# The next pair's first EM round ahead of the last phi and g products

## The edit

The pair's first EM round (`gather`, `apply_w1`, `square_norms`, `next_bases` of round 0) and its second logits move from the slot of the pair to the end of the slot before it; there they stand between the last phi and g products of image a, ahead of and behind its `g_phi`. The rest of a's map (`apply_ww`, `apply_theta`) and the average of b's second norm move to the head of the next slot, as do the third result products of the odd images. The first gather gets a wait for the norm of the last round of the pair in front. ScalarE sums three of the four half images of the pair after next at the end of a slot, the stores change places, and in the last two slots the results go to banks 0 and 1 in turn. The semaphores of the last transposes become separate ones. No operation is added or removed in the full slots. The lists of ScalarE, VectorE and GpSimd are reordered throughout; of them the diff shows the places where the moved steps stand. TensorE's is shown whole.

```diff
--- before.py
+++ after.py
-        act_em = steps("act_em", ["ln0", "rsq0", "exp1", "zhi1", "ln1", "rsq1", "exp2", "zhi2", "zt0", "zt1", "ln2", "rsq2", "mt"])
+        act_em = steps("act_em", ["ln0", "rsq0", "exp1", "zhi1", "ln1", "rsq1", "exp2", "zhi2", "ln2", "rsq2", "zt0", "zt1", "mt"])
         pe_em = steps("pe_em", ["mass0", "v0", "u0", "n20", "mp0", "logits1", "mass1", "v1", "u1", "n21", "mp1", "logits2",
-                                "mass2", "v2", "zt0", "u2", "zt1", "n22", "mt"])
+                                "mass2", "v2", "u2", "n22"])
+        pe_zt = steps("pe_zt", ["zt0", "zt1"])
+        pe_mt = steps("pe_mt", ["mt"])
         pe_rec = steps("pe_rec", ["rec0", "rec1", "rec2", "rec3"])
...
                     store(t * PAIR - 4, 0, 0)
-                    store(t * PAIR - 4, 0, 1)
...
                     load(t + 2)
+                if lp:
+                    store(t * PAIR - 4, 0, 1)
                 if em:
...
+                if gn:
+                    rsqrt(g, 0)
+                if lp:
+                    finish(p, 1, t - 2, 1, 6 if em else 1)
                 if cv:
                     pg_hi(a, 3)
-                if lp and not gn:
-                    finish(p, 1, t - 2, 1, 6 if cv else 2)
-                if lp:
-                    finish(p, 1, t - 2, 2)
                 if lp and not cv:
-                    finish(p, 1, t - 2, 3, 2)
-                if cv:
-                    norm_x1(b, 1, 0)
+                    finish(p, 1, t - 2, 2, 0)
+                    finish(p, 1, t - 2, 3, 1)
+                if more:
+                    for k in range(PC - 1):
+                        sum_x(g + 1, k)
+                        sumsq_x(g + 1, k)
 
...
+                if em:
+                    soft_shift(t, 1)
+                if lp:
+                    uu_parts(a - 2)
+                if em:
+                    soft_prob(t, 1)
+                if lp:
+                    group_x1(p)
...
+                if lp:
+                    map_sum(a - 2, 0)
...
+                if gn:
+                    mean_mass(g, 0)
                 if cv:
                     pg_lo(a, 1)
+                if gn:
+                    mean_v(g, 0)
+                if cv:
+                    dve.wait_ge(*vec_x1(b, "x1_2"))
+                    stats_x1(1, 0, 1)
+                if gn:
+                    square_u(g, 0)
+                if cv:
                     pg_lo(a, 2)
+                    stats_x1(1, 1, 1)
+                if gn:
+                    normalise(g, 0)
+                if cv:
+                    pg_lo(a, 3)
+                if gn:
+                    next_bases(g, 0)
+                if first:
...
                     if i == 0:
                         pe.wait_ge(*hi(e, f"zhi{r}"))
+                        if r == 0 and exists(e - 1):
+
+                            pe.wait_ge(*vec_em(e - 1, "ny2"))
                     for tile in range(NT):
...
+                first = not em and gn
+                if first:
+                    average_x(g)
+                if lp:
+                    apply_ww(a - 2)
+                if lq:
+                    result(q, 1, 2, *((act_out(q, "out1"), 6) if em else (act_out(q, "out0"), 0)))
                 if cv:
 
                     pe.wait_ge(*act_em(t - 1, "mt"))
                     rebuild(a, 0, 0, None)
                     rebuild(a, 0, 1, None)
-                if em:
-                    apply_w1(t, 0)
-                if lp and cv:
-                    result(a - 2, 0, 0, act_out(q, "out3") if lq and em else None)
-                if em:
-                    square_norms(t, 0)
-                if cv and not em:
+                if lp:
+                    average_x1(p, act_out(q, "out2" if em else "out1") if lq else vec_gn2(a - 2, "grp"))
+                    apply_theta(a - 2, vec_gn2(p, "grp"))
+                if em:
+                    gather(t, 1)
+                if lq:
+                    result(q, 1, 3, *((vec_l1(a - 2, "af1"), 6) if em else (act_out(q, "out1"), 1)))
+                if cv:
+                    conv2(a, 0, vec_x1(a - 1, "x1_2") if exists(a - 1) else None)
+                if em:
+                    apply_w1(t, 1)
+                if cv:
                     rebuild(a, 0, 2, None)
                     rebuild(a, 0, 3, None)
-                if cv:
-                    if not em:
-                        pe.wait_ge(*act_out(q, "out3"))
-                    conv2(a, 0, vec_x1(a - 1, "x1_2") if exists(a - 1) else None)
+                if lp:
+                    result(a - 2, 0, 0, *((act_out(q, "out3") if lq else None, 6) if em else (act_out(q, "out2"), 0)))
+                if em:
+                    square_norms(t, 1)
+                if gn and not first:
+                    average_x(g)
+                if cv:
                     conv2(a, 1, vec_x1(a - 1, "x1_3") if exists(a - 1) else None)
                 if em:
-                    next_bases(t, 0)
-                if cv and em:
-                    rebuild(a, 0, 2, None)
-                    rebuild(a, 0, 3, None)
-                if em:
-                    round_logits(t, 1)
+                    next_bases(t, 1)
+                if lp:
+                    result(a - 2, 0, 1, *((act_out(a - 2, "out0"), 6) if em else (act_out(q, "out3"), 1)))
+                if em:
+                    round_logits(t, 2)
                 if cv:
                     conv2(a, 2, None)
-                if lp and cv:
-                    result(a - 2, 0, 1, act_out(a - 2, "out0"))
                 if lp:
 
                     phi_g(p, 1, 0, vec_cv(a, "rl2") if cv else None)
-                if em:
-                    gather(t, 1)
+                if cv:
+                    conv2(a, 3, None)
+                if lp:
+                    result(a - 2, 0, 2, *((act_out(a - 2, "out1"), 6) if em else (act_out(a - 2, "out0"), 0)))
+                if em:
+                    gather(t, 2)
                 if lp:
                     phi_g(p, 1, 1, vec_cv(a, "rl3") if cv else None)
                 if em:
-                    apply_w1(t, 1)
+                    apply_w1(t, 2)
                 if lp:
                     phi_g(p, 1, 2, None)
                 if em:
-                    square_norms(t, 1)
-                if gn:
-                    average_x(g)
-                if cv:
-                    conv2(a, 3, None)
-                if lp and cv:
-                    result(a - 2, 0, 2, act_out(a - 2, "out1"))
-                if em:
-                    next_bases(t, 1)
+                    square_norms(t, 2)
                 if lp:
                     phi_g(p, 1, 3, None)
-                if em:
-                    round_logits(t, 2)
+                    result(a - 2, 0, 3, *((act_out(a - 2, "out2"), 6) if em else (act_out(a - 2, "out1"), 1)))
                 if cv:
                     rebuild(b, 1, 0, vec_l1(p, "pl2") if lp else vec_cv(a, "rl2"))
-                if lp and cv and not em:
-                    result(a - 2, 0, 3, act_out(a - 2, "out2"))
-                if cv:
                     rebuild(b, 1, 1, vec_l1(p, "pl3") if lp else vec_cv(a, "rl3"))
-                if lp and cv and em:
-                    result(a - 2, 0, 3, act_out(a - 2, "out2"))
-                if lp and not cv:
-                    result(a - 2, 0, 2, act_out(a - 2, "out0"))
+                    average_x1(a, act_out(a - 2, "out3" if em else "out1") if lp else None)
                 if lp:
 
                     g_phi(p, vec_gn1(g, "grp") if gn else vec_l1(p - 1, "biasa"))
-                if lp and not cv:
-                    result(a - 2, 0, 3, act_out(a - 2, "out1"), 2)
-                if cv:
-                    average_x1(a, act_out(a - 2, "out3") if lp else None)
+                if cv:
+                    conv2(b, 0, vec_x1(a, "x1_2"))
                     rebuild(b, 1, 2, None)
                     rebuild(b, 1, 3, None)
-                    conv2(b, 0, vec_x1(a, "x1_2"))
-                if em:
-                    gather(t, 2)
                 if lp:
                     apply_ww(p)
                 if cv:
                     conv2(b, 1, vec_x1(a, "x1_3"))
                 if em:
                     transpose_z(t, 0, cv)
-                    apply_w1(t, 2)
                     transpose_z(t, 1, cv)
+                if gn:
+                    round_logits(g, 0)
+                if lp:
+                    apply_theta(p, vec_gn2(a, "grp") if cv else vec_l1(a - 2, "af1"))
                 if cv:
                     conv2(b, 2, None)
-                if lp:
-                    apply_theta(p, vec_gn2(a, "grp") if cv else act_out(p - 1, "out3"))
-                if em:
-                    square_norms(t, 2)
-                if cv:
                     conv2(b, 3, None)
-                if gn:
-                    round_logits(g, 0)
-                if lp:
-                    result(p, 1, 0, None)
-                if cv:
```

(144 more changed lines are left out.)

246 lines of the change are left out of this document (85 added, 161 removed).

## The program it belongs to

```python
# block 1: EM attention, m = mu at the start
x = einsum(conv1_w, x) + conv1_b
for _ in range(3):
    z = softmax(x_t @ m)                 # 1024 tokens x 32 bases
    m = l2norm(xf @ (z / (EPS + z.sum(tokens))))
out = batch_norm(conv2_w @ relu(m @ z.T))        # x = x + out
# block 2: non-local block
f = theta(x).T @ phi(x) / N
z = batch_norm(w_w @ (f @ g(x)).T + w_b) + x     # x = x + z
```

## Where the time went without the edit

| | before |
|---|---|
| median of 3 runs | 670.4 us |
| profiled execution, its time / its span | 667.26 / 665.5 us |
| TensorE busy | 536.5 us (81%) |
| VectorE busy | 511.6 us (77%) |
| ScalarE busy | 372.5 us (56%) |
| GpSimd busy | 158.2 us (24%) |
| mean granted TensorE clock | 0.943 |

### Its profile

The page is one execution under the profiler, slowest core; times in us unless marked ns, Lnnn a source line. Parts: engine busy times, 40 slices in busy tenths (PEclk is TensorE's granted clock), DMA queues, the critical chain, the costliest instruction groups (busy, mean ns, idle before and its releaser), DMA issues. The chain is left out here.

```text
span 665.5 us, 19373 instructions
## 1 busy us (share of the span) xinstructions
PE 536.5 (81%) x8202; PEld 381.2 (57%) x8202; DVE 511.6 (77%) x1369; ACT 372.5 (56%) x564; POOL 158.2 (24%) x99
## 2 busy tenths in 40 slices
PE   0254557687999799989998998989998999889876
PEld 0153545366576567656765666666765667545543
DVE  5657758868978887888789788978788878867642
ACT  4414726562777467764786378646865423555352
POOL 1500500160205220431134021602052200320220
PEclk9996658698999999999999899999999899999899
DMA  6660190175018800791059303960086004211022
GB/s 263 108 211 1 27 270 24 65 115 204 2 49 169 261 3 3 199 264 48 2 162 233 116 2 116 170 224 2 15 224 146 2 2 160 65 64 64 0 96 96
DMA packets 81270, 70.63 MB, mean 106 GB/s; under 512 B 68640, under 2 KB 68640, under 8 KB 81056
## 3 DMA queue, kind: packets, MB, share of 16 engines
q1 hardware_dynamic: 81184, 69.39, 38.2%
HBM read 35.83 MB, written 16.78 MB: 79 GB/s over the span
## 5 line engine op out<-in xcount | busy, mean ns | idle before, releaser
L410 POOL TENSOR_TENSOR x_l<-x,x_h 128x1024 f16<-128x1024 f32 x32 | 68.9, 2154 | 88.7 <-ACT x_h L537 87.4
L428 POOL TENSOR_TENSOR x_l<-xs,x_h 128x1024 f16<-128x1024 f32 (+1 forms) x32 | 69.0, 2169 | 77.1 <-ACT x_h L524 77.1
L529 ACT ACTIVATE x<-x,gshift,gscale 128x1024 f32<-128x1024 f32 x32 | 39.5, 1235 | 53.7 <-DVE gshift L863 53.7
L997 DVE SCALAR_TENSOR_TENSOR pg_l<-ps,pg_h 128x512 f16<-128x512 f32 x64 | 43.6, 682 | 29.3 <-ACT pg_h L477 29.3
L477 ACT ACTIVATE pg_h<-ps 128x512 f16<-128x512 f32 x64 | 37.6, 596 | 47.0 <-PE ps L1232 47.0
L1226 PE MATMUL ps<-wpg_h,x_h 128*128 128x256 f16 x256 | 60.4, 276 | 0.0
L1226 PE MATMUL ps<-wpg_l,x_h 128*128 128x256 f16 x256 | 60.3, 276 | 0.0
L1226 PE MATMUL ps<-x_h,a_h 128*128 128x512 f16 x128 | 48.9, 382 | 6.0 <-DVE a_h L1020 5.9
L404 POOL TENSOR_TENSOR rstd<-gv,minus_half 128x2 f32<-128x2 f32 x16 | 11.1, 696 | 166.7 <-DVE gv L827 166.7
L1226 PE MATMUL ps<-mp_h,x_h 128*128 128x32 f16 x768 | 42.2, 179 | 10.2 <-ACT x_h L524 8.9
L1226 PEld LDWEIGHTS ps<-mp_h,x_h 128*128 128x128 f16 x768 | 40.6, 97 | 15.3 <-ACT x_h L524 9.0
(11 more groups left out here) (228 smaller groups left out, 1518.3 us busy)
## 6 DMA issues: line engine op xcount, KB each, us to landing
image<-x_dram SPq DMA_DIRECT2D x16, 1024.0 KB, 7.2
xres<-x_dram SPq DMA_DIRECT2D x16, 1024.0 KB, 7.7
out_dram<-pack SPq DMA_DIRECT2D x16, 512.0 KB, 6.5
out_dram<-ob SPq DMA_DIRECT2D x16, 512.0 KB, 6.6
pack<-pack_dram SPq DMA_DIRECT2D x1, 1280.0 KB, 11.7
pack<-pack_dram SPq DMA_DIRECT2D x1, 939.0 KB, 4.7
xt_h<-x_h SPq DMA_TRANSPOSE x32, 4.1
xt_l<-x_l SPq DMA_TRANSPOSE x32, 3.4
```

The source lines that it names most:

```text
L410: nc.gpsimd.tensor_tensor(x1l[:, i, ct, :], x1[:, i, ct, :], x1h[:, i, ct, :], ALU.subtract).then_inc(pool_gn2.sem, 1)
L428: nc.gpsimd.tensor_tensor(xl[:, k, 0:n], xs[:, k, 0:n], xh[:, k, 0:n], ALU.subtract).then_inc(pool_gn1.sem, 1)
L529: nc.scalar.activation(x1[:, i, ct, :], x1[:, i, ct, :], ACT.Identity, bias=gshift2[:, ct:ct + 1], scale=gscale2[:, ct:ct + 1]).then_inc(a ...
L997: nc.vector.scalar_tensor_tensor(pl[:, 2 * j:2 * j + 2, :].rearrange("p t c -> p (t c)"), ps[:, 4 + j % 2, :], S_PHI / (S_XN * S_W), ph[:, ...
```

## On the chip

New time over old: 1.083, so slower.

The kernel after takes 724.5 us (median of 4 runs, 720.87 to 725.13) against 669.3 us for the kernel before beside it (665.56 to 670.51). The ratio is 1.083 with a 95% interval of 1.078 to 1.088: slower by 8%, above the predicted range.

What follows compares the result with a forecast made beforehand. TensorE was taken to set the pace, with its idle time to be won. Terms of -12 (waits closed), +3 (softmax), -3 (front) and 0 (end) summed to -12 us, from 670.4 to 658 us, range 643 to 675 us.

Steps and rivals of the forecast that it cites:

- TensorE sets the pace in the full slots, and what can be won is its idle time: Steady stretches: TensorE busy 67.03 of 75 us, VectorE 63.99; named TensorE waits to win from total 16.3 us, 150 to 525 us.
- The waits for mat_l and gm close, with parts of others: -12 us: TensorE's full slots: waits for mat_l and gm (8.8 us) and 3 of 7.5 us for mv and rec_l close: about -12 us.
- The 2.2 us that the prediction gave to mv: TensorE's wait for mv, 150 to 525 us; with rec_l 7.5 us, of which 3 should close.
- the wrong counter-term: Second round's gather follows its own logits closely, so VectorE's and ScalarE's softmax chain may show: +3 us.
- The second round's softmax may show as 0.5 us in each of 6 pairs: +3 us: Second round's gather, only a few small products behind its logits: softmax chain on VectorE and ScalarE may show, +3 us.
- At the front, -3 us: Pipeline start: next pair's first round fills TensorE's gap, but can hold up the last bases' transposes: -3 us net.
- At the end, 0: End of the kernel: the last image's chain is as long as before: 0.
- The strongest way to the other side: Second pair's first-round small steps hold up VectorE and TensorE queues, 1.5 us in 7 pairs: 679 us; slower over 1%: 0.19.

## Looking back

### Why the prediction was wrong

**The measured outcome and its main cause.** The kernel went from 669.3 to 724.5 us, 8% slower, where 658 us had been forecast. The main cause is the place of the pair's last norm in VectorE's list, together with GpSimd's subtractions. The change puts this norm ahead of the next pair's first softmax and of steps that TensorE's convolution and map are waiting for, and there it also meets two of GpSimd's subtractions, behind which its steps of 0.2 us take up to 2.18 us: the norm takes 5.25 us instead of 2.67. With only the later steps of this norm put behind that softmax and the map's parts, the kernel took 694.0 us instead of 724.5: this one place is worth 30.5 of the 55.2 us. The same move made on top of other edits gave 26.5 us (701.9 to 675.4) and 37.0 us (718.5 to 681.5).

**The second cause, and what lies over the first.** Cutting GpSimd's subtractions into quarters, in the same order, took the kernel after from 724.5 to 701.2 us and the kernel before only from 667.5 to 666.2 us. With the subtractions on 8 of 1024 columns in both kernels (674.2 and 648.5 us), 25.7 us of the loss are left. So 29.5 us need both the new order and GpSimd's subtractions. Much of these 29.5 us and of the 30.5 us of the last norm is the same time: once the norm and two other steps had been moved, quarters gave 6.1 us (681.5 to 675.4) instead of 23.3. In the kernel after with 8 columns the last norm still stands early, takes 2.66 us, and TensorE's wait for x is 0.9 us instead of 11.3. How much the norm's place costs with GpSimd out of the way altogether was not tried.

**What is left.** With the subtractions on 8 columns, TensorE waits 14.0 us in ten waits between 150 and 525 us for the bases m in the kernel after, where the largest total in the kernel before with the same edit is 5.3 us; all its waits together grew from 28.1 to 42.0 us. Those for m are the norm chains of the first and second rounds, 1.1 and 1.7 us each pair. The new orders put a phi and g product, or one conv2 product and the small average, between the squared norms and the next bases, and this is shorter than the chain through ScalarE and VectorE. A pair costs 70.2 us there against 67.3, which these 2.8 us would account for; the rest of the 25.7 us lies ahead of the first copy of the bases and behind the last. That the waits for m are the cause is read from the waits; no run isolates it.

**Step by step.**

- *TensorE sets the pace in the full slots, and what can be won is its idle time.* This described the kernel before, where TensorE was busy 67.03 us of 75 and VectorE 63.99. It drew nothing from VectorE's having only 11 us to spare as well: when its list comes in the wrong order, TensorE waits for it. Afterwards neither engine was above 84% from 300 to 375 us, and TensorE's busy time fell to 62.61 us.
- *The waits for mat_l and gm close, with parts of others: -12 us.* TensorE's wait for mat_l, the low part of phi times g, closed (4.6 us to none), that for gm, the group means, kept 4.4 us, and several others vanished from TensorE's list. The 2.2 us that the prediction gave to mv are a wait for a result copy of ScalarE, ahead of the product with mv; waits of this kind at that product grew to 6.4 us. The new waits were larger: 14.0 us for m (the bases) and 11.3 us for x (the sum of conv2's result and the image, which frees the bank that conv2 writes next), and that for rec_l (the low part of the rebuilt images) grew from 5.3 to 12.7 us. The direction of this term was right for mat_l, but it was set against the wrong counter-term.
- *The second round's softmax may show as 0.5 us in each of 6 pairs: +3 us.* This step failed. It looked for the cost at the second round's gather, but from 150 to 525 us TensorE's wait for the softmax's result zz, 2.2 us before, is gone from its list in the kernel after. The cost lay ahead of it, in what VectorE has to do before the softmax of the first round. The prediction passed over the new wait of the first gather for the last norm, and with it the whole norm's move ahead of that softmax: 4.36 us a pair, as 30.5 / 7.
- *Nothing was set down for GpSimd.* This term is missing without a reason. GpSimd was 24% busy, and the kernel before had two hold-ups a pair, 1.08 us at gscale and 1.57 us at bias; it took 648.5 instead of 667.5 us with the subtractions on 8 columns, so they were not free there either. The new order moved others of the same kind into the chain: the kernel after took 50.3 us less with the same edit (674.2 instead of 724.5).
- *At the front, -3 us.* It was +2.9 us: the first copy of the bases came at 96.8 instead of 93.9 us. From 50 to 100 us the granted clock stayed at 0.62 of full speed.
- *At the end, 0.* It was 0.3 us.
- *The strongest way to the other side: the small steps of the first round hold up the in-order queues, 1.5 us in each of 7 pairs, 679 us.* The kind of mechanism was the right one, but the steps were only in part: TensorE's wait for the first round's norm is 1.1 us a pair, while the larger part comes from the last norm of the pair in front and from the hold-ups behind GpSimd, which this way does not name. In all a pair costs 7.2 us more, about five times as much.

**TensorE's clock.** Its 8202 matmuls took 545.1 us busy instead of 536.5, at a mean granted clock of 0.910 instead of 0.943. From 300 to 375 us, with more idle gaps, the granted clock fell from 1.00, the upper level of 2.4 GHz throughout, to 0.95. How much of the 55 us it is was not separated. Seven runs of the kernel before, at mean granted clocks from 0.933 to 0.968, took 665.0 to 668.7 us, so it may be small; 0.910 lies outside these.

### What to carry to other kernels

When a step moves on an engine that works in order, look first at what it is now ahead of, and at any new semaphore wait that forces the place: here only the first of nine small steps had to come early, and moving all of them cost 30 us. Lay the moved steps over the timeline of GpSimd as well, since a VectorE step of 0.2 us with its inputs in SBUF took 2.18 us here beside a GpSimd subtraction of 2.13 us. Cutting the GpSimd instruction bounds each hold-up and not their sum: in quarters, the last norm still took 4.76 us instead of 5.25. A place where VectorE works from PSUM was not held up in these traces. A wait that names a result tells where the chain surfaces: moving two steps, so that results named by two of the longest waits came earlier, gave 6 us, and moving what stood ahead of them gave a further 37.

### What the runs showed of the hardware that was not expected

- The hold-up lasts to the end of the GpSimd instruction that runs, and VectorE gets one step in between two of them: nyy ended with the first subtraction, and norm waited for the whole second one, 2.18 us for a step of 0.22. With the subtractions in quarters, nyy, norm and den took 0.65, 0.60 and 0.57 us one after another.
- Cutting GpSimd's subtractions into four raised its busy time from 157.3 to 186.6 us on the kernel after and from 158.2 to 186.3 us on the kernel before. There VectorE's busy time fell by 11.2 us, but TensorE's wait for x_l grew from 4.4 to 9.3 us between 150 and 525 us, and the time hardly changed: 666.2 instead of 667.5 us.
- The kernel before would take 648.5 instead of 667.5 us if the subtractions were almost nothing, 2.8% less, although quarters gave it 0.1%. VectorE's busy time is 490.3 us there instead of 511.6, and TensorE's wait for x_l, 4.4 us in six waits between 150 and 525 us, is absent. How the 19 us divide between the two was not tried.
